# Attention output of all four chunks in one group, probabilities transposed in place

## The diff under test

- `probs` has a slot for each of the 8 units, and `probsT` is gone: the transposed unit is copied back over its own slot.
- `probs_v` of both halves runs behind the next pair's first scores. Only the last pair keeps half 0 between the transposes.
- With it `att_hi` and `att_lo` of half 0 move into the next step, and `mask_scores` waits for `pv_done` of the pair before in place of `tr_done`.
- v's two banks are swapped, with the waits that belong to them.
- The store of the pair before is issued between the writing and the reading back of the norm rows.
- In every pair `normalise` of unit 7 stands ahead of `scale_h0`, and `place_qk` of chunk 0 ahead of `hi_h0`.
- In the opening the split of W0 comes behind the rows of m, several steps of the first pair stand in another order, and GpSimd takes layer 1's inverse root ahead of the centring in the first pair.

```diff
@@ -92,11 +92,11 @@
         kT = sb("kT", [P, C, PAIR, P])
-        probs = sb("probs", [P, SLOTS, HC, P])
-        nmax = sb("nmax", [P, SLOTS, HC])
-        sums = sb("sums", [P, SLOTS, HC])
-        rsums = sb("rsums", [P, SLOTS, HC])
-        probsT = sb("probsT", [P, SLOTS, HC, P])
+
+        probs = sb("probs", [P, UNITS, HC, P])
+        nmax = sb("nmax", [P, UNITS, HC])
+        sums = sb("sums", [P, UNITS, HC])
+        rsums = sb("rsums", [P, UNITS, HC])
         attT_hi = sb("attT_hi", [P, C, PAIR, P], F32R)
@@ -116,7 +116,7 @@
         x0_bank, x1_bank, t_bank = [1, 2], [1, 2], [7, 6]
-        hw_bank, v_bank, o_bank = [5, 6], [5, 4], [5, 6]
+        hw_bank, v_bank, o_bank = [5, 6], [4, 5], [5, 6]
         alpha_bank = 6
@@ -203,8 +203,8 @@
-        wq0T_sb = probs[:].rearrange("p s h k -> p s (h k)")
-        wk0T_sb = probsT[:].rearrange("p s h k -> p s (h k)")
+        wq0T_sb = probs[:, 0:SLOTS].rearrange("p s h k -> p s (h k)")
+        wk0T_sb = probs[:, SLOTS:UNITS].rearrange("p s h k -> p s (h k)")
         stage = [wq0T_sb, wk0T_sb, xs[:].rearrange("p a b d -> p (a b) d")]
@@ -268,7 +268,7 @@
-            def spread_norm(n):
+            def write_norm(n):
@@ -276,6 +276,8 @@
                              allow_slow_non_contiguous=True).then_inc(row_out, 16)
+
+            def read_norm(n):
                 wait(sp, row_out, n, 32, -32)
@@ -301,9 +303,11 @@
                     load_adj(g + 2)
-                    spread_norm(g + 2)
+                    write_norm(g + 2)
                 if prev:
                     store(g - 1, 1 - parity)
+                if more2:
+                    read_norm(g + 2)
@@ -349,9 +353,13 @@
                     inverse_root(g + 2, 0)
+                if not prev:
+                    inverse_root(g + 1, 1)
+                if more2:
                     centre(g + 2)
-                if more:
+                if prev and more:
                     inverse_root(g + 1, 1)
+                if more:
                     add_bo(g + 1, 1 - parity)
@@ -428,19 +436,16 @@
             def exp_scores(g, u):
-                s = u % SLOTS
                 wait(act, max_ready, g, UNITS, u + 1)
                 for j in range(HC):
-                    last = nc.scalar.activation(probs[:, s, j], probs[:, s, j], ACT.Exp,
-                                                bias=nmax[:, s, j:j + 1], accum_out=sums[:, s, j:j + 1])
+                    last = nc.scalar.activation(probs[:, u, j], probs[:, u, j], ACT.Exp,
+                                                bias=nmax[:, u, j:j + 1], accum_out=sums[:, u, j:j + 1])
                 last.then_inc(exp_ready, 1)
...
             def copy_probsT(g, u):
-                if u == SLOTS:
-
-                    wait(act, pv_done, g, 2, 1)
+
                 wait(act, tr_done, g, UNITS, u + 1)
-                nc.scalar.activation(probsT[:, u % SLOTS].rearrange("p h q -> p (h q)"), banks[:, tr_bank[u]],
+                nc.scalar.activation(probs[:, u].rearrange("p h q -> p (h q)"), banks[:, tr_bank[u]],
                                      ACT.Copy).then_inc(probsT_ready, 1)
@@ -451,19 +456,19 @@
-            split_hi_weight(W0)
             relu_h0(0)
...
                 m_row(r)
+            split_hi_weight(W0)
+            copy_t(0, 0)
             split_hi_weight(WQ)
-            copy_t(0, 0)
             copy_t(0, 1)
...
             exp_alpha(0)
+            scale_hw(0, 0)
             relu_h0(1)
-            scale_hw(0, 0)
+            scale_hw(0, 1)
             split_hi_weight(WV)
-            scale_hw(0, 1)
             split_hi_weight(WO)
@@ -478,6 +483,7 @@
                 if prev:
+                    att_hi(g - 1, 0)
                     att_hi(g - 1, 1)
@@ -490,9 +496,12 @@
                 copy_probsT(g, 1)
+                if not prev:
+                    scale_hw(n, 0)
                 exp_scores(g, 4)
-                if more:
+                if prev and more:
                     scale_hw(n, 0)
+                if more:
                     scale_hw(n, 1)
@@ -508,14 +517,14 @@
                 copy_probsT(g, 6)
+                if more:
+                    place_qk(n, 0)
                 if more2:
...
                 if more:
-                    place_qk(n, 0)
                     place_qk(n, 1)
...
                 if more:
-                    att_hi(g, 0)
                     place_qk(n, 2)
@@ -620,28 +629,26 @@
             def mask_scores(g, parity, u):
-                s, i = u % SLOTS, u % SLOTS
+                i = u % SLOTS
                 b = u % PAIR
...
-                wait(dve, tr_done, g, UNITS, u + 1 - SLOTS)
+                wait(dve, pv_done, g, 2, u // SLOTS - 1)
                 mask_b = mask_add[:, parity, b:b + 1].to_broadcast([P, HC, P])
-                nc.vector.scalar_tensor_tensor(probs[:, s], banks[:, 0:HC, i * P:(i + 1) * P],
+                nc.vector.scalar_tensor_tensor(probs[:, u], banks[:, 0:HC, i * P:(i + 1) * P],
                                                SCALE, mask_b, ALU.mult, ALU.add).then_inc(score_masked, 1)
...
             def row_max(g, u):
-                s = u % SLOTS
                 wait(dve, score_masked, g, UNITS, u + 1)
-                nc.vector.tensor_reduce(nmax[:, s], probs[:, s], AXIS.X, ALU.max,
+                nc.vector.tensor_reduce(nmax[:, u], probs[:, u], AXIS.X, ALU.max,
                                         negate=True).then_inc(max_ready, 1)
...
             def normalise(g, u):
-                s = u % SLOTS
                 wait(dve, exp_ready, g, UNITS, u + 1)
-                nc.vector.reciprocal(rsums[:, s], sums[:, s]).then_inc(rsum_ready, 1)
+                nc.vector.reciprocal(rsums[:, u], sums[:, u]).then_inc(rsum_ready, 1)
                 wait(dve, rsum_ready, g, UNITS, u + 1)
-                nc.vector.tensor_tensor(probs[:, s], probs[:, s],
-                                        rsums[:, s].rearrange("p (h a) -> p h a", a=1).to_broadcast([P, HC, P]),
+                nc.vector.tensor_tensor(probs[:, u], probs[:, u],
+                                        rsums[:, u].rearrange("p (h a) -> p h a", a=1).to_broadcast([P, HC, P]),
                                         ALU.mult).then_inc(probs_ready, 1)
@@ -677,16 +684,16 @@
             masks(0, 0)
-            split_lo_weight(W0)
             split_h0(0)
...
                 m_row(r)
+            split_lo_weight(W0)
             norm0_stats(1, 1)
...
             mask_alpha(0)
+            alpha_sums(0)
             split_lo_weight(WK)
-            alpha_sums(0)
@@ -707,14 +714,18 @@
                 mask_scores(g, parity, 0)
+                if not prev:
+                    row_max(g, 0)
                 mask_scores(g, parity, 1)
-                row_max(g, 0)
+                if prev:
+                    row_max(g, 0)
                 row_max(g, 1)
                 if prev:
+                    att_lo(g - 1, 0)
                     att_lo(g - 1, 1)
...
                     masks(n, 1 - parity)
-                if more2:
+                if prev and more2:
                     norm0_stats(n + 1, parity)
@@ -722,6 +733,8 @@
                 normalise(g, 1)
+                if not prev:
+                    norm0_stats(n + 1, parity)
                 if prev:
@@ -730,8 +743,10 @@
                 normalise(g, 3)
+                if not prev:
+                    alpha_sums(n)
                 mask_scores(g, parity, 5)
-                if more:
+                if prev and more:
                     alpha_sums(n)
@@ -755,12 +770,12 @@
                     lo_h1(n, 1)
+                normalise(g, 7)
                 if more2:
                     scale_h0(n + 1)
-                normalise(g, 7)
-                if more2:
                     lo_h0(n + 1)
-                att_lo(g, 0)
+                if not more:
+                    att_lo(g, 0)
@@ -880,15 +895,15 @@
             def project_v(g, b, more):
-                if b == 0 and more:
+                if b == 0:
+
+                    wait(pe, probsT_ready, g, UNITS, 3)
+                elif more:
...
                     wait(pe, x1_ready, g, 2, 3)
-                elif b == 0:
+                else:
...
                     wait(pe, y_ready, g, 2, -1)
-                else:
-
-                    wait(pe, probsT_ready, g, UNITS, 3)
                 by_rows(banks[:, v_bank[b]], hT1_hi, hT1_lo, b, v_hi, v_lo).then_inc(v_done, 1)
@@ -931,7 +946,7 @@
                 for j in range(HC):
-                    last = nc.tensor.transpose(banks[:, tr_bank[u], chunk(j)], probs[:, u % SLOTS, j], ident[:])
+                    last = nc.tensor.transpose(banks[:, tr_bank[u], chunk(j)], probs[:, u, j], ident[:])
                 last.then_inc(tr_done, 1)
@@ -944,7 +959,7 @@
                                                     v[:, b, head * DH:(head + 1) * DH],
-                                                    probsT[:, i * PAIR + b, j], start=True, stop=True)
```

(18 more changed lines are left out.)

## The program it belongs to

```python
h = relu(layernorm(x))
alpha = softmax(where(adj != 0, relu((h @ wq) @ (h @ wk).T), 0), axis=1)
x = x + alpha @ (h @ weight)                       # layer 0
h = relu(layernorm(x))
q, k, v = heads(h @ Wq + bq), heads(h @ Wk + bk), heads(h @ Wv + bv)   # 16 heads of 32
attn = softmax(where(adj == 0, -inf, q @ k.T / sqrt(32)), axis=-1)
x = x + merge(attn @ v) @ Wo + bo                  # layer 1
```

## Where the time went without the edit

| what | before |
|---|---|
| time, median of 3 (lowest to highest) | 1528.31 us (1528.31 to 1530.4) |
| profiled execution, its own time | 1534.69 us |
| its span | 1532.8 us |
| PE busy | 1513.5 us (99%) |
| DVE, ACT, POOL busy | 1062.8, 906.7, 192.3 us |
| mean granted TensorE clock | 0.998 |
| granted clock, 25 to 30 us and 85 to 90 us | 0.66 and 0.66 |
| matmul busy of 20 to 25 us and 85 to 90 us | 1.22 and 3.31 us |
| scores of one pair to those of the next (705.24, 751.60) | 46.36 us |

### Its profile

The page is one execution under the profiler, slowest core; times in us unless marked ns, Lnnn a source line. Parts: engine busy times, 40 slices in busy tenths (PEclk is TensorE's granted clock), DMA queues, the critical chain, the costliest instruction groups (busy, mean ns, idle before and its releaser), DMA issues.

```text
span 1532.8 us, 35102 instructions
## 1 busy us (share of the span) xinstructions
PE 1513.5 (99%) x12980; PEld 1317.7 (86%) x12980; DVE 1062.8 (69%) x2127; ACT 906.7 (59%) x3117; POOL 192.3 (13%) x133
## 2 busy tenths in 40 slices
PE   8999999999999999999999999999999999999998
PEld 5788888988889888889888889888898888898887
DVE  4766776767766767767667767677667677676765
ACT  3555655655655656656656556566565565565566
POOL 0011110011110111100111101111001111001100
PEclk9999999999999999999999999999999999999999
DMA  6211111111111111111112111111101111111000
GB/s 213 63 42 49 55 41 41 34 55 48 55 41 40 35 48 55 41 42 33 55 48 55 41 41 34 48 55 43 52 24 52 48 55 41 41 34 54 21 15 28
DMA packets 65349, 73.50 MB, mean 48 GB/s; under 512 B 21168, under 2 KB 37552, under 8 KB 65328
## 3 DMA queue, kind: packets, MB, share of 16 engines
q1 hardware_dynamic: 63600, 72.95, 16.2%
q10 hardware_dynamic: 1728, 0.27, 0.1%
HBM read 56.37 MB, written 16.84 MB: 48 GB/s over the span
## 4 chain that ended last, share of the span: by engine, by line
issue 50%; DMA 27%; PE 11%; POOL 9%; SPq 1%; DVE 1%; ACT 1%; POOLq 0%; DVEq 0%
DMA norm_rows<-rstd 17%; DMA norm_row<-norm_rows 8%; POOL xT_sb L338 4%; POOL rstd L325 3%; POOL xs L331 2%; PE banks L791 2%; PE banks L792 1%; PE banks L793 1%; PE banks L779 1%; PE banks L781 1%; PE banks L780 1%; PE banks L934 1%; SPq L275 1%; DMA xs<-in_L_gnn_weight 1%; PE banks L906 1%
## 5 line engine op out<-in xcount | busy, mean ns | idle before, releaser
L434 ACT ACTIVATE probs<-probs,nmax 128x128 f32<-128x128 f32 x1024 | 396.7, 393 | 39.8 <-DVE nmax L635 39.6
L629 DVE SCALAR_TENSOR_TENSOR probs<-banks,mask_add 128x512 f32<-128x512 f32 x256 | 170.5, 687 | 119.5 <-PE banks L906 68.2
L643 DVE TENSOR_TENSOR probs<-probs,rsums 128x512 f32<-128x512 f32 x256 | 245.3, 958 | 8.7
L651 DVE SCALAR_TENSOR_TENSOR attT_lo<-banks,bv,attT_hi 128x256 fp32r<-128x256 f32 x126 | 55.2, 480 | 208.8 <-ACT attT_hi L450 208.8
L434 ACT ACTIVATION_READ_ACCUMULATOR probs<-probs,nmax 128x1 f32 x1024 | 196.3, 192 | 0.0
L635 DVE TENSOR_REDUCE nmax<-probs 128x4 f32<-128x512 f32 x256 | 171.0, 678 | 0.0
L443 ACT ACTIVATE probsT<-banks 128x512 f32<-128x512 f32 x256 | 144.3, 591 | 42.6 <-PE banks L934 40.2
L934 PE MATMUL banks<-ident,probs 128*128 128x128 f32 x1024 | 154.0, 277 | 1.5 <-DVE probs L643 1.5
L791 PE MATMUL banks<-hT_hi,m_hi 128*128 128x256 f32 x512 | 147.9, 289 | 3.8 <-DVE m_lo L673 3.8
L791 PE MATMUL banks<-hT_hi,wq_hi 128*128 128x256 f32 x512 | 149.5, 292 | 0.0
L325 POOL TENSOR_TENSOR rstd<-var_eps,minus_half 128x2 f32<-128x2 f32 x64 | 44.6, 696 | 826.8 <-DVE var_eps L541 826.8
(11 more groups left out here) (102 smaller groups left out, 3669.8 us busy)
## 6 DMA issues: line engine op xcount, KB each, us to landing
x_in_sb<-in_x SPq DMA_DIRECT2D x32, 512.0 KB, 3.4
out_x<-xs SPq DMA_DIRECT2D x31, 512.0 KB, 5.4
xT_sb<-in_xT SPq DMA_DIRECT2D x30, 512.0 KB, 3.4
norm_row<-norm_rows SPq DMA_DIRECT2D x30, 256.0 KB, 4.8
adj_sb<-in_adj SPq DMA_DIRECT2D x32, 128.0 KB, 2.2
adjT_sb<-in_adjT SPq DMA_DIRECT2D x32, 128.0 KB, 2.3
probs<-in_L_gnn_wq SPq DMA_DIRECT2D x4, 256.0 KB, 6.1
probsT<-in_L_gnn_wk SPq DMA_DIRECT2D x4, 256.0 KB, 7.1
```

The costliest lines, as they stand in the source:

```text
L434: last = nc.scalar.activation(probs[:, s, j], probs[:, s, j], ACT.Exp, bias=nmax[:, s, j:j + 1], accum_out=sums[:, s, j:j + 1])
L629: nc.vector.scalar_tensor_tensor(probs[:, s], banks[:, 0:HC, i * P:(i + 1) * P], SCALE, mask_b, ALU.mult, ALU.add).then_inc(score_masked, 1)
L643: nc.vector.tensor_tensor(probs[:, s], probs[:, s], rsums[:, s].rearrange("p (h a) -> p h a", a=1).to_broadcast([P, HC, P]), ALU.mult).the ...
```

## Expected

TensorE, with matmuls busy 99% of the span, was taken to bound the kernel. Savings of 7 + 3.4 + 2.5 + 2.4 + 1 - 1, about 15 us, gave a forecast of 1514 us, between 1507 and 1521.

## Measured

Slower: a run takes 1.2% more time than it did.

| | before | after |
|---|---|---|
| time, median (lowest to highest) | 1528.31 us (1527.24 to 1530.4), 4 runs | 1546.59 us (1546.29 to 1547.15), 4 runs |
| profiled execution, its own time | 1534.69 us | 1546.41 us |
| its span | 1532.8 us | 1544.3 us |
| PE busy | 1513.5 us (99%) | 1513.5 us (98%) |
| DVE, ACT, POOL busy | 1062.8, 906.7, 192.3 us | 1055.9, 904.8, 193.8 us |

The ratio of after to before is 1.0118, with a 95% interval from 1.0101 to 1.0136. The kernel got slower by 18.3 us, or 1.2%, and the forecast was 14 us faster. The profiled execution of before lay 6.4 us above its median, so the two spans differ by only 11.5 us; times are compared by the medians.

A forecast was written before the change was run, and what follows sets the result against it.

The forecast's parts named there:

- Joining saves 0.23 us a pair: Probabilities-times-v product on TensorE: one group instead of two saves 0.17 + 0.06 us in each of 31 pairs, about 7 us.
- The opening and its waits: Start of the kernel: W0's later split, the earlier inverse root and less low-clock time were to save 5.9 us in all.
- splitting W0 later: In the opening, putting W0's split behind the rows of m should return about 2.5 of 3.8 us of waiting.
- taking the inverse root first: In the opening, taking the inverse root ahead of the centring should return 2.4 us of waiting.
- the clock: Behind the gaps of the opening, a little less time at a low granted clock was to add 1 us of saving.
- The 3.4 us for the residual: TensorE's wait for the residual: starting v in the other bank removes 3.4 us, and an earlier store shortens what it awaits.
- The price is slack: Unit 0's normalising comes about 1.7 us later, its transposes move back 0.84 us; some 0.7 us of slack remains.
- The sentence on the other side: At unit 0, slack runs out; TensorE waits some 0.8 us per pair, 25 us in all, giving 1538 us; slower 0.03.
- waits elsewhere: Waits at places the forecast did not specify were to cost 1 us in all, subtracted from the saving.

## Afterwards

### Why the prediction was wrong

**What decided the time.** The change took a product of 32 matmuls, which lasted 1.0 us, from between the transposes of units 4 and 5. TensorE then came to unit 5 before VectorE had normalised it: that one normalising took 2.90 us instead of 0.69, because it started 0.04 us behind GpSimd's 2.40 us addition of the output bias. The transposes of units 4, 5 and 6 went from 0.53 + 1.03 to 2.51 us in every pair. With only the product put back (and its two evictions and splits), the kernel took 1519.3 us instead of 1546.6. With the product left in its new place and only the bias added later, it took 1513.7 us and showed no such wait. The same later addition in the kernel before, where the product covers the collision, took 1524.3 us against 1524.7. All but the 1546.6 were measured in a second session, in which the kernel before took 1524.7 us instead of 1528.3; the differences of 27 and 33 us are far larger than that.

**Joining saves 0.23 us a pair: right in kind, a little too large.** This term stood for one run of 64 matmuls in place of two runs of 32. With the bias added late in both, the changed kernel took 46.20 us a pair and the kernel before 46.39, which is 0.19. The product itself went from 2.02 to 1.88 us and the twelve transposes from 1.38 to 1.36, so 0.16 is seen where the forecast put 0.17 for the product and 0.06 for the transposes. By the 0.19 it is about 6 us in all instead of 7.

**The opening and its waits: about the size that was said.** The prediction put 2.5 us on splitting W0 later, 2.4 us on taking the inverse root first and 1 us on the clock, 5.9 in all. The second pair's first scores came 10.8 us earlier (89.8 instead of 100.6 us), but this is more than was saved. About 1.0 us of it was only moved: the first pair's product of probabilities and v for its first four units now runs behind these scores. With that product put back, the step from the first pair's first scores to the second's took 37.1 us instead of 36.2. And the profiled execution of the kernel before was a long one. In the second session the kernel before with the bias added late reached these scores at 96.5 us, and the changed kernel with the product put back at 91.3, 5.2 us earlier. The wait for m's low part fell from 3.8 to 0.2 us, and the two stretches at a mean granted clock of 0.66 ran at 1.00; no run takes the three terms apart.

**The 3.4 us for the residual: the wait went, but it was no fair term.** The forecast read it from one profiled execution whose own time was 1534.69 us, against a median of 1528.31. Five of its pairs took more than 47.3 us, its quiet ones 46.37. The kernel before with only the bias added later was profiled at 1523.80 us, 0.5 us under its median, and shows no such wait. How much of it was there in the timed runs no trace shows.

**The step that failed: "The price is slack."** The forecast looked for the price in one place, unit 0's normalising after the two added evictions and splits. There it was right: the slack was put at 0.7 us, and after shows it to be 0.80 (start us, duration us). Counted from the pair's first scores, the normalising came 1.6 us later (1.7 forecast) and the transposes 0.9 (0.84 forecast):

```profile
719.24 0.69 DVE L650 TENSOR_TENSOR probs<-probs,rsums 128x512 f32<-128x512 f32 x1
...
720.73 0.60 PE L949 MATMUL banks<-ident,probs 128*128 128x128 f32 x4
```

It didn't ask the same of the units behind the place that the product left. Removing 1.0 us of TensorE's work there brings the transposes of units 5 and 6 forward by 1.0 us against VectorE, and the trace of before had the number: unit 5 was ready at 741.05 us and its transposes started at 741.55, a slack of 0.5 us. That leaves it half a microsecond short. Behind it unit 6's normalising ended at 742.17 us (741.48 + 0.69) in after, and its transposes started at 742.30, which explains the second stop. The sentence on the other side ("TensorE waits some 0.8 us in each pair") came near the size, but by luck: it named unit 0, for which TensorE showed no wait between 110 and 1480 us, and slower had 3 chances in 100.

**The 1 us for "waits elsewhere"** is the term of the sum that was mis-sized: the waits measured about 1 us per pair, some 30 us. With the bias added late, which takes them away, the changed kernel was 11.0 us faster than the kernel before in the same session, against 15 us forecast.

**A page that bears on it.** VectorE's normalising reads two operands from SBUF, and so does GpSimd's addition. The Trainium skill, page "SBUF — State Buffer", section "Who interferes with whom", says that a VectorE instruction with two SBUF inputs contends with a GpSimd instruction that reads SBUF, that the ports they share are an exclusive lock, and that the order of issue decides who blocks. The traces agree in both orders: VectorE second took 2.90 us instead of 0.69, GpSimd second took 3.32 us instead of 2.40. In both the second one was done about 0.15 us sooner than if it had begun only when the first had ended.

### What to carry to other kernels

A group of matmuls in the middle of a chain is also time in which the other engines catch up. Before moving it, compute for each consumer behind its old place when its input is ready and when the engine will now come for it, in the trace of before. And look at the slowest instance of each instruction on that path, not at the mean: a normalising that takes 2.9 us once in eight hides in a mean of 961 ns, and it was the one that counted. A gain elsewhere may be bought back cheaply: here one more wait on GpSimd, which was busy 13% of the span, turned 18 us of loss into 11 us of gain, each against the kernel before in its own session. And when such a collision is moved, look where it lands: in both kernels with the later addition it met another instruction, and cost nothing only because TensorE did not wait for that one.

### What the runs showed of the hardware

Two instructions of VectorE and GpSimd that both read two tensors in SBUF did not share the time when they overlapped. The VectorE one, started 0.04 us later, ended 0.54 us behind the end of GpSimd's, so it ran most of its 0.69 us after it. The GpSimd one, started 0.16 us behind a VectorE instruction of 1.22 us, took 0.92 us longer. A third case is VectorE's split of the next input in the kernel before with the later addition: started at 739.36 us, while GpSimd's addition ran until 740.66, it ended at 741.74 and took 2.38 us instead of 1.22. In all three the one that started first kept its time and the other paid. TensorE's products kept their rate: the stretch of v's projection took 6.01 us in after, where it overlaps the collision, and 6.01 in the changed kernel with the later addition, where it does not.
